# A graph-attention kernel: the search for a softmax threshold goes over from ratios to steps, row scaling by degree moves from a matmul to the eviction, and the written orders of five engines are redrawn

## The chip, the cores and the metric

The kernel runs on one core of a Trainium2 chip. The metric is the device time of one execution in microseconds (us). Five engines work side by side, each through its own instructions in order: PE (TensorE, matmul), DVE (VectorE), ACT (ScalarE), POOL (GpSimd) and SP (SyncE, which here issues the DMAs). They meet at semaphores.

## The reference, cut to what matters

`x` has 2048 rows of 512 float32 values; `adj` is 2048 x 2048, sparse, with positive weights and a full diagonal. Four graph layers follow each other; each adds its result to `x`. All that the change touches is the first, with h the rectified layer norm of x:

```python
h = jnp.maximum(_layernorm(x, axis=-1), 0.0)
S = adj + eye(n); R = S / clip(S.sum(axis=1, keepdims=True), 1e-12)
Xf, Xa = h, h
for s in range(2):
    logits = (Xa @ W1) @ W2 @ (Xa @ W3).T
    # A: of each row's softmax, the largest entries up to a mass of 0.9, renormalised
    A = top_p_softmax(logits, 0.9)
    Xf = R @ Xf
    Xa = A @ Xa
    Z = Z + (Xf @ U1[s] + Xa @ U2[s])
x = x + layernorm(h + Z) * gamma + beta
```

The three later layers (dense attention with a mask from adj, attention over an edge list, and an eight-head graph attention with an MLP) stand in functions that are the same before and after.

## The kernel before

**Tiles.** The 2048 rows are 16 tiles of 128 rows. `graph_phase` computes both steps (s = 0, 1). Its PSUM holds two banks sets: `psL` for the scores of a tile (128 x 2048), of which two are used in turn for the first six tiles of a step (the ramp) and one after that, and `psT` and `psS` for transposes and products, two banks each. Ten slots of `prob` hold the exponentials of ten tiles.

**The threshold search.** The mass of 0.9 is met by a bisection, 21 rounds for each tile. A round sums those entries of the row that are at least a trial value, compares the sum with 0.9 of the total, and moves the threshold. Tiles are given out in two ways. DVE takes four batches per step, `BATCHES` = tiles 1 to 4, 6 to 9, 11 to 13, and 15 alone (items `rnd:s.b` of its order, one per round; L632 to L672): one pass over 2048 columns per tile (L659), then small instructions for the batch. For batches of several tiles POOL multiplies out both possible next trials beside it (`hl`, L600, L601). ACT takes tiles 0, 5, 10 and 14 as lanes (items `S:s.i` and `R:s.i`, a Sign pass at L791 and a Relu pass at L795, and behind these five small ones, L796 to L802); in step 1 it also does the first 8 rounds of tile 15, and DVE the rest. The next trial comes from the last by a factor, one of two ratios by the outcome (`spread`, `middle`; for a batch of one tile a multiplication of `floor` by `up[k]` at L655 and a predicated copy at L672).

**What PE does.** For each tile: scores (`scores`, L960), then, once DVE has masked the row (`mask`, L682), 16 transposes (`tr`) and 16 products with the rows of Xa (`mm`, L1039), whose result is evicted (`xa`), turned (`turn`), and multiplied into keys and queries (`kq`) and output sums (`uy`, `ue`). Between them stand `B`, the products of h with U1[0] and U1[1] (L969), and `rel`, the products with adj: 16 matmuls for R (L991), one that adds the tile's own row by the identity, and one that adds an earlier sum `row_in` through a diagonal matrix `diag` of the degree (L985), since the eviction (`rele`) multiplies the whole by `inv_degree`. `diag` is made on ACT ahead of each `rel` (item `dg`, L878). The degree of a row is counted by ACT (`deg`, L737) as rows of adj arrive, and `inv` on DVE inverts all 16 tiles' degrees at once.

**The opening.** Four groups of four tiles: DVE normalises and rectifies them (L66), PE transposes (L924), ACT copies the transposes to `XT` (L746), PE multiplies by the key and query weights (L932), ACT copies out keys (L755) and queries (L756); the queries go to memory through two slots of `y_row`, so that groups 2 and 3 wait for the stores of 0 and 1.

**What sets the order.** PE, ACT, DVE, POOL and SP each follow a list written out in the file, the dictionary `ORDER`, item by item; `listed(engine)` reads it. An item such as `exp:0.3` issues that tile's instructions with the waits they need, and what stands behind it on its engine waits too. In the ramp of step 0 ACT's list reads `exp:0.0 deg:0.5 exp:0.1 S:0.0 R:0.0 exp:0.2 deg:0.6 exp:0.3 deg:0.7 S:0.0 R:0.0 exp:0.4 exp:0.5`. After `scores:s.5` PE goes on only when all six exponentials of the ramp are done, since B and rel use the second set of scores' banks. Tile 15 is the last of a step (`final`): step 1's scores need its keys, and so its mask, its transposes and `km`.

Of the kernel before, what the change touches and what calls it, by code (L numbers as in the profile page):

```python
# [17 lines left out]
BISECT_STEPS = 21  # L18

# [2251 lines left out]
```

## Time and profile before

| | us |
|---|---|
| Three runs | 2688.05, 2696.35, 2686.79 (median 2688.05) |
| Profiled execution, device time | 2683.22 |
| Its span from first to last instruction | 2681.4 |
| PE busy | 2493.2 (93%) |
| DVE busy | 2146.4 (80%) |
| ACT busy | 1564.2 (58%) |
| POOL busy | 415.7 (16%) |

The shares are means over the whole program. The stage with the change ends near 1564 us of the span; the shares within it stand in the first group of rows below. A row's time is the start of its first instruction, counted from the start of the span; "idle before" is how long the engine itself had nothing to run, and what released it.

### The profile page before, as it was taken

Reading aid. Unit: us, or ns where it says so; the run is one execution under the profiler, and the core shown is the slowest. Engines: PE = TensorE matmul, PEld = TensorE weight load, DVE = VectorE, ACT = ScalarE, POOL = GpSimd, SP = SyncE. Lnnn points to the kernel's source line nnn. Section 1 sums busy time; section 2 is a strip of 40 time slices with the busy share of each in tenths; the row PEclk is TensorE's granted clock in tenths of the full one; section 3 lists DMA queues with packets and bytes.
Section 4 is the critical chain, followed back from the end, with each engine's and each line's share of the span. In section 5 each row is a group of like instructions: output and inputs, shape, how many; then the busy total and the mean of one; then the engine's idle time right before and its main releaser. Section 6 shows DMA issues by size and latency. Waiting matters only on the chain. (4 is left out here: it accounts for less than half of the span.)

```text
span 2681.4 us, 23242 instructions
## 1 busy us (share of the span) xinstructions
PE 2493.2 (93%) x7936; PEld 1099.1 (41%) x7936; DVE 2146.4 (80%) x2433; ACT 1564.2 (58%) x2523; POOL 415.7 (16%) x276
## 2 busy tenths in 40 slices
PE   5899988989886999999999989999999998999999
PEld 2344444444442444444444444444444443222224
DVE  5899999999987999999999966355555556899883
ACT  6999999999429999997998321122222224021202
POOL 0222022245202212231355100000000000000000
PEclk8899999999997999999999999999999998999999
DMA  6413211101100342222221130322222321001202
GB/s 247 159 38 126 63 31 38 49 32 30 38 10 30 95 136 81 74 76 92 76 91 52 32 133 32 106 94 95 93 96 87 102 79 62 32 17 49 88 11 85
DMA packets 140845, 198.06 MB, mean 74 GB/s; under 512 B 14440, under 2 KB 88104, under 8 KB 135344
## 3 DMA queue, kind: packets, MB, share of 16 engines
q1 hardware_dynamic: 140720, 196.50, 22.7%
q8 instruction: 66, 1.08, 0.2%
q14 instruction: 59, 0.48, 0.1%
HBM read 149.76 MB, written 46.17 MB: 73 GB/s over the span
## 5 line engine op out<-in xcount | busy, mean ns | idle before, releaser
L659 DVE SCALAR_TENSOR_TENSOR g_junk<-g_prob,g_next_trial 128x2048 uint8<-128x2048 f32 x462 | 1094.3, 2369 | 15.5
L795 ACT ACTIVATE g_junk_act<-g_prob,g_neg_trial 128x2048 uint8<-128x2048 f32 x176 | 352.0, 2000 | 3.4
L791 ACT ACTIVATE g_junk_act<-g_prob,g_neg_trial 128x2048 uint8<-128x2048 f32 x176 | 352.1, 2001 | 2.1
L600 POOL TENSOR_SCALAR g_met_trial<-g_next_trial 128x4 f32<-128x4 f32 (+1 forms) x126 | 157.3, 1249 | 996.3 <-DVE g_next_trial L665 737.9
L1039 PE MATMUL g_psum<-g_B,g_late_room 128*128 128x512 f32 x512 | 233.5, 602 | 15.3 <-ACT g_late_room L712 10.4
L2164 PE MATMUL e_acc<-e_prob,Wh 128*64 128x512 f32 x1024 | 231.0, 601 | 12.7 <-DVE e_prob L2133 12.7
L2133 DVE SCALAR_TENSOR_TENSOR e_prob<-e_source,reach,edge 128x2048 f32<-128x2048 f32 (+1 forms) x128 | 225.0, 1811 | 20.7 <-PE e_acc L2164 11.1
L601 POOL TENSOR_SCALAR g_next_trial<-g_next_trial 128x4 f32<-128x4 f32 (+1 forms) x126 | 228.4, 1813 | 9.0
L991 PE MATMUL g_psum<-room,g_adj_T 128*128 128x512 f32 x512 | 222.9, 592 | 7.4 <-DMA g_adj_T<-in_adj_t_dram 7.4
L1499 PE MATMUL t_psO<-V,t_PT 128*128 128x512 f32 x512 | 228.0, 593 | 0.8 <-ACT t_PT L1390 0.8
L1480 PE MATMUL t_psL<-hT,Wh 128*128 128x512 f32 x512 | 222.5, 592 | 3.8 <-DVE room L1344 2.4
L1039 PE MATMUL g_psum<-room,g_late_room 128*128 128x512 f32 x480 | 219.7, 604 | 4.4 <-ACT g_late_room L717 4.3
L991 PE MATMUL g_psum<-g_B,g_adj_T 128*128 128x512 f32 x512 | 222.6, 592 | 0.2 <-DMA g_adj_T<-in_adj_t_dram 0.2
L991 PEld LDWEIGHTS g_psum<-room,g_adj_T 128*128 128x128 f32 x512 | 97.1, 190 | 130.5 <-issue 121.5
L1480 PEld LDWEIGHTS t_psL<-hT,Wh 128*128 128x128 f32 x512 | 97.0, 190 | 126.0 <-issue 122.7
L991 PEld LDWEIGHTS g_psum<-g_B,g_adj_T 128*128 128x128 f32 x512 | 97.2, 190 | 123.0 <-issue 122.0
L1039 PEld LDWEIGHTS g_psum<-g_B,g_late_room 128*128 128x128 f32 x512 | 95.2, 192 | 127.1 <-issue 107.2
L2164 PEld LDWEIGHTS e_acc<-e_prob,Wh 128*64 128x64 f32 x1024 | 70.6, 138 | 172.2 <-issue 158.1
L1323 DVE TENSOR_TENSOR t_x_rows<-t_x_rows,t_o_row 128x512 f32<-128x512 f32 x16 | 11.1, 692 | 161.6 <-ACT t_o_row L1427 161.6
L1499 PEld LDWEIGHTS t_psO<-V,t_PT 128*128 128x128 f32 x512 | 93.5, 190 | 101.0 <-issue 99.5
L1039 PEld LDWEIGHTS g_psum<-room,g_late_room 128*128 128x128 f32 x480 | 89.4, 194 | 108.6 <-issue 101.3
L1390 ACT COPY t_PT<-t_psT 128x512 f32<-128x512 f32 x64 | 37.3, 587 | 164.7 <-PE t_psT L1452 164.7
(241 smaller groups left out, 3264.2 us busy)
## 6 DMA issues: line engine op xcount, KB each, us to landing
g_adj_T<-in_adj_t_dram SPq DMA_DIRECT2D x256, 128.0 KB, 2.4
room<-in_adj_dram SPq DMA_DIRECT2D x16, 1024.0 KB, 8.1
room<-in_adj_t_dram SPq DMA_DIRECT2D x16, 1024.0 KB, 6.0
g_late_room<-in_adj_dram SPq DMA_DIRECT2D x12, 1024.0 KB, 5.3
y<-g_late_room SPq DMA_DIRECT2D x32, 256.0 KB, 2.6
g_row_in<-y SPq DMA_DIRECT2D x32, 256.0 KB, 2.9
x<-t_x_rows SPq DMA_DIRECT2D x32, 256.0 KB, 2.5
e_source<-src SPq DMA_DIRECT2D x6, 1024.0 KB, 6.3
```

Of the source, the lines that this page charges most:

```text
L600: nc.gpsimd.tensor_scalar(met_trial[:, k % 2, 0:w], next_trial[:, k % 2, 0:w], hi, None, ALU.mult).then_inc(choices_set, 1)
L601: nc.gpsimd.tensor_scalar(next_trial[:, (k + 1) % 2, 0:w], next_trial[:, k % 2, 0:w], lo, None, ALU.mult)\
L659: chain(nc.vector.scalar_tensor_tensor(out=junk[:, :], in0=row, scalar=at[:, m:m + 1], in1=row, op0=ALU.is_ge, op1=ALU.mult, accum_out=mas ...
L791: chain(nc.scalar.activation(junk_act[:, :], row, ACT.Sign, bias=neg_trial[:, :], accum_out=balance[:, :]))
L795: chain(nc.scalar.activation(junk_act[:, :], row, ACT.Relu, bias=neg_trial[:, :], accum_out=excess[:, :]))
L991: mm = nc.tensor.matmul(bank, adj_T[:, m % RING, jj, :], rows[:, j, :], start=False, stop=(j == NT - 1))
L1039: mm = nc.tensor.matmul(bank, turned, rows[:, j, :], start=(j == 0), stop=(j == NT - 1))
L1390: nc.scalar.copy(out, psT[turn % 2][0:out.shape[0], :]).then_inc(t_emptied, 1)
L1480: mm = nc.tensor.matmul(psL[:, c * 512:(c + 1) * 512], qT[:, k, i * P:(i + 1) * P], hT[:, k, c * 512:(c + 1) * 512], start=(k == 0), stop= ...
L1499: mm = nc.tensor.matmul(psO[:, :], PT[:, (j * CH + c) % 4, n * P:(n + 1) * P], V[:, m, :], start=(m == 0), stop=(m == NT - 1))
L2133: nc.vector.scalar_tensor_tensor(out=tile_of(q, j, e), in0=source_of(p, e)[:, lo:hi], scalar=reach[:, j, h:h + 1], in1=edge[:, j, lo:hi], ...
L2164: mm = nc.tensor.matmul(acc[use % RING][e * HID:(e + 1) * HID, :], head_rows(2 * p + e, j), tile_of(q, j, e)[:, c * C:(c + 1) * C], start= ...
```

## The change

Six edits, all in `graph_phase` and in `ORDER`:

- **Search by ratios, then by steps.** The first 8 of 21 rounds (`FINE_FROM`) stay as they were. From there on, ACT's lanes and DVE's batch of one tile move the trial by adding plus or minus a fixed step. Batches of several tiles keep the ratios for all 21 rounds. On ACT a fine round ends with one instruction (`neg_trial` from `reached`, a step and itself) where there were two (`factor`, then `neg_trial`). On DVE three small instructions (trial, met, predicated copy) become two (side, trial).
- **Tile 15 of step 0** gets its first 6 rounds on ACT (`S:0.15 R:0.15`), as tile 15 of step 1 had 8; that one has 7 now. DVE's rounds of tile 15 go from 21 to 15 in step 0 and from 13 to 14 in step 1.
- **Rows scaled by degree at eviction.** The evictions of B for step 0 and of `uy` multiply by the degree, so `rel` adds `row_in` through the identity; the 32 `dg` items and `diag` go. `inv` is split in two halves of eight tiles (`DEGREE_PART`), and the evictions wait for them.
- **Ramp exponentials ahead of lanes.** In ACT's list of both steps the ramp's exponentials stand before the first rounds. A small Exp ahead of the list brings the table load forward.
- **Opening.** DVE stores h unrectified; ACT's copies of its transposes are Relu instead of Copy; DVE rectifies the rows in place after the four groups. Queries are staged in four slots, with no wait for a store.
- **Orders redrawn.** All five lists are new around this: among others `uy:0.11` and `ue:0.11` move from before tile 15 to behind step 1's ramp, and scores of tiles 6 to 8 of step 0 come two `rel` earlier.

```diff
@@ ORDER, PE, before tile 15 of step 0 and in step 1's ramp @@
-tr:0.12.3 mm:0.12.2 mm:0.12.3 tr:0.13.0 tr:0.13.1 uy:0.11 turn:0.12 mm:0.13.0 kq:0.12 tr:0.13.2 mm:0.13.1 tr:0.13.3 mm:0.13.2
-mm:0.13.3 turn:0.13 ue:0.11 kq:0.13 tr:0.15.0 tr:0.15.1 km:0.15.0 km:0.15.1 tr:0.15.2 tr:0.15.3 km:0.15.2 km:0.15.3 scores:1.0
-scores:1.1 scores:1.2 scores:1.3 scores:1.4 scores:1.5 uy:0.14 ue:0.14 uy:0.12 ue:0.12 uy:0.13 ue:0.13 mm:0.15.0 mm:0.15.1
+tr:0.12.3 mm:0.12.2 mm:0.12.3 tr:0.13.0 tr:0.13.1 turn:0.12 mm:0.13.0 kq:0.12 tr:0.13.2 mm:0.13.1 tr:0.13.3 mm:0.13.2 mm:0.13.3
+turn:0.13 tr:0.15.0 tr:0.15.1 kq:0.13 km:0.15.0 km:0.15.1 tr:0.15.2 tr:0.15.3 km:0.15.2 km:0.15.3 scores:1.0 scores:1.1
+scores:1.2 scores:1.3 scores:1.4 scores:1.5 uy:0.14 ue:0.14 uy:0.11 ue:0.11 uy:0.12 ue:0.12 uy:0.13 ue:0.13 mm:0.15.0 mm:0.15.1
@@ ORDER, ACT, step 0's ramp @@
-deg:0.3 deg:0.4 exp:0.0 deg:0.5 exp:0.1 S:0.0 R:0.0 exp:0.2 deg:0.6 exp:0.3 deg:0.7 S:0.0 R:0.0 exp:0.4 exp:0.5 deg:0.8 deg:0.9
+deg:0.3 deg:0.4 exp:0.0 exp:0.1 exp:0.2 deg:0.5 exp:0.3 deg:0.6 exp:0.4 deg:0.7 exp:0.5 deg:0.8 S:0.0 Be:1.0 R:0.0 Be:0.0
+R:0.14 uee:0.9 S:0.15 uye:0.10 R:0.15 uee:0.10 S:0.15 R:0.15 pt:0.14.0 pt:0.14.1 S:0.15 R:0.15 pt:0.14.2 S:0.15 pt:0.14.3
+R:0.15 S:0.15 xa:0.14 R:0.15 xat:0.14 S:0.15 kqe:0.14 pt:0.11.0 pt:0.11.1 R:0.15 pt:0.11.2 pt:0.11.3 xa:0.11 pt:0.12.0
@@ ORDER, ACT, step 1's ramp @@
+xat:0.13 pt:0.15.0 pt:0.15.1 kqe:0.13 pt:0.15.2 pt:0.15.3 kqe:0.15 exp:1.0 exp:1.1 exp:1.2 exp:1.3 exp:1.4 S:1.0 exp:1.5 R:1.0
@@ graph_phase @@
+    FINE = BISECT_STEPS - FINE_FROM
+    FINE_WIDTH = math.exp(WIDTH / 2 ** FINE_FROM) - 1
+    raised = up[:FINE_FROM] + [1 + FINE_WIDTH / 2]
+    quarter = [FINE_WIDTH / 2 ** (n + 2) / raised[FINE_FROM] for n in range(FINE)]
+    step_values = quarter[:-1] + [-quarter[-1], quarter[-1] + 2.1e-6]
@@ vector @@
-                                 sqrt_asked, sqrt_done, g, relu=True, arrived=() if g else x_first_tile)
+                                 sqrt_asked, sqrt_done, g, relu=False, arrived=() if g else x_first_tile)
                 dve.sem_inc(h_ready, 1)
+            for g in range(G):
+                rows = X[:, g * T:(g + 1) * T, :]
+                dve.wait_ge(t_filled, (g + 1) * KT)
+                nc.vector.tensor_scalar(rows, rows, 0.0, None, ALU.max).then_inc(x_raised, 1)
...
-                    if not paired:
-                        chain(nc.vector.tensor_scalar(trial[:, 0:w], floor[:, 0:w], up[k], None, ALU.mult))
+                    if not paired and k <= FINE_FROM:
+                        chain(nc.vector.tensor_scalar(trial[:, 0:w], floor[:, 0:w], raised[k], None, ALU.mult))
+                    if not paired and k == FINE_FROM:
+                        chain(nc.vector.tensor_scalar(row_step[:, :], step_size[:, :], trial[:, 0:1], 2.0, ALU.mult, ALU.mult))
...
+                    if not paired and k >= FINE_FROM:
+                        last = k + 1 == BISECT_STEPS
+                        step = row_step[:, k - FINE_FROM:k - FINE_FROM + 1]
+                        chain(nc.vector.tensor_scalar(side[:, :], mass[:, 0:1], goal[:, 0:1], 0.5, ALU.is_lt if last else ALU.is_ge,
+                                                      ALU.subtract))
...
+                        chain(nc.vector.scalar_tensor_tensor(out=floor[:, 0:1] if last else trial[:, 0:1], in0=side[:, :], scalar=step,
+                                                             in1=trial[:, 0:1], op0=ALU.mult, op1=ALU.add))
+                        continue
...
-                    dve.wait_ge(degree_done, NT)
+                    dve.wait_ge(degree_done, (i + 1) * DEGREE_PART)
@@ scalar @@
-                    nc.scalar.copy(XT[:, k, part], psL[0][:, k * 512:(k + 1) * 512]).then_inc(t_emptied, 1)
+                    nc.scalar.activation(XT[:, k, part], psL[0][:, k * 512:(k + 1) * 512], ACT.Relu).then_inc(t_emptied, 1)
...
-                if g >= 2:
-                    act.wait_ge(q0_out[g % 2], 16)
...
-                nc.scalar.copy(y_row[A:2 * A, g % 2, :], psS[(1 + g) % 2][A:2 * A, :]).then_inc(q_staged, 1)
+                nc.scalar.copy(q_stage[A:2 * A, g, :], psS[(1 + g) % 2][A:2 * A, :]).then_inc(q_staged, 1)
...
+            chain(nc.scalar.activation(factor[:, :], n_column[:, :], ACT.Exp, scale=-1.0))
...
+                    if k >= FINE_FROM:
+                        chain(nc.scalar.activation(neg_trial[:, :], reached[:, :], ACT.Identity, scale=step, bias=neg_trial[:, :]))
+                        continue
...
-                    empty("uy", (s, i), y_room((what, s, i)))
+                    act.wait_ge(inverse_done, NT // DEGREE_PART)
+                    empty("uy", (s, i), y_room((what, s, i)), degree[:, i:i + 1])
...
-                elif what == "dg":
-                    act.wait_ge(inverse_done, 1)
-                    if related[s, i]:
-                        act.wait_ge(diag_used, related[s, i])
-                    nc.scalar.activation(diag[:, :], ident[:, :], ACT.Copy, scale=degree[:, i:i + 1]).then_inc(diag_made, 1)
...
-                        empty("B", (s, i), c_room((what, s, i)))
+                        act.wait_ge(inverse_done, i // DEGREE_PART + 1)
+                        empty("B", (s, i), c_room((what, s, i)), degree[:, i:i + 1])
@@ tensor @@
-                    pe.wait_ge(diag_made, related[s, i] + 1)
-                    nc.tensor.matmul(bank, diag[:, :], row_in[:, m % 2, :], start=False, stop=False).then_inc(diag_used, 1)
+                    nc.tensor.matmul(bank, ident[:, :], row_in[:, m % 2, :], start=False, stop=False)
```

## Rows read from the trace of the kernel before

**Rows 1.** Windows: start:end and length, busy us (instructions) by engine, granted clock, DMA.

```profile
0.00:46.00 46.00, 28.46 (x118) 17.44 (x120) 27.86 (x104) 25.82 (x43) 0.83 (x6) 1.00 0.77 277
46.00:83.20 37.20, 13.71 (x36) 4.24 (x33) 14.60 (x9) 32.61 (x42) 1.50 (x1) 0.65 0.46 163
83.20:300.00 216.80, 214.54 (x516) 93.06 (x516) 212.41 (x215) 208.22 (x323) 51.58 (x42) 0.99 0.29 97
300.00:703.50 403.50, 364.87 (x1056) 175.06 (x1055) 389.51 (x410) 379.07 (x614) 134.51 (x82) 0.96 0.14 42
703.50:794.00 90.50, 78.32 (x259) 40.09 (x259) 86.89 (x137) 17.92 (x38) 2.60 (x3) 0.94 0.02 8
794.00:839.70 45.70, 22.89 (x97) 12.18 (x97) 17.65 (x11) 35.01 (x51) 3.56 (x2) 0.72 0.04 10
839.70:1564.00 724.30, 690.45 (x1828) 315.08 (x1828) 692.24 (x753) 608.04 (x969) 218.19 (x140) 0.99 0.26 79
0.00:1564.00 1564.00, 1413.24 (x3904) 657.15 (x3904) 1441.14 (x1634) 1306.69 (x2076) 412.78 (x273) 0.96 0.23 74
```

**Rows 2.** Timeline of the opening: start, us, engine, line, operation [idle before <-releaser].

```profile
11.23 1.23 DVE L66 TENSOR_SCALAR room<-room 128x2048 f32<-128x2048 f32 x1
...
28.03 2.06 ACT L746 COPY g_prob<-g_psum 128x512 f32<-128x512 f32 x4 [0.27 <-PE g_psum L924]
...
35.42 1.19 ACT L755 COPY g_KK<-g_psum 64x512 f32<-64x512 f32 x2 [2.83 <-DMA q<-g_late_room]
...
42.99 3.27 PE L960 MATMUL g_psum<-g_KK,g_q_tile 64*128 64x512 f32 x14 [1.27 <-ACT g_KK L755]
```

**Rows 3.** Timeline of step 0's ramp: PE, ACT and DVE.

```profile
51.03 3.79 PE L960 MATMUL g_psum<-g_KK,g_kq_row 64*128 64x512 f32 x8 [4.34 <-ACT g_prob L780]
...
59.32 2.00 ACT L791 ACTIVATE g_junk_act<-g_prob,g_neg_trial 128x2048 uint8<-128x2048 f32 x1
...
81.64 2.35 DVE L659 SCALAR_TENSOR_TENSOR g_junk<-g_prob,g_next_trial 128x2048 uint8<-128x2048 f32 x1
...
83.20 1.22 PE L969 MATMUL g_psum<-g_U,g_prob 128*128 128x512 f32 x1 [9.88 <-ACT g_prob L780]
```

**Rows 4.** ACT: ends of rounds (timeline), and the diagonals by their line.

```profile
64.65 0.39 ACT L799 ACTIVATE g_factor<-g_reached,g_middle,g_spread 128x1 f32<-128x1 f32 x1
65.06 0.29 ACT L802 ACTIVATE g_neg_trial<-g_neg_trial,g_factor 128x1 f32<-128x1 f32 x1
...
693.71 0.29 ACT L804 ACTIVATE g_lane_floor<-g_neg_trial,g_factor 128x1 f32<-128x1 f32 x1
...
L878 ACT ACTIVATE g_diag<-ident,g_degree x32: 384/401/425, 144.2 to 1368.8; 128x128 f32<-128x128 f32 x32
```

**Rows 5.** Timeline of DVE: one round of tile 15, step 0.

```profile
729.66 2.35 DVE L659 SCALAR_TENSOR_TENSOR g_junk<-g_prob,g_trial 128x2048 uint8<-128x2048 f32 x1
...
732.05 0.16 DVE L661 TENSOR_TENSOR g_met<-g_mass,g_goal 128x1 int32<-128x1 f32 x1
732.25 0.22 DVE L672 COPY_PREDICATED_SCALAR g_floor<-g_met,g_trial 128x1 f32 x1
732.50 0.15 DVE L655 TENSOR_SCALAR g_trial<-g_floor 128x1 f32<-128x1 f32 x1
```

**Rows 6.** Timeline of PE and ACT: tile 15, step 1's ramp, the last tile.

```profile
759.36 3.60 PE L1076 MATMUL g_psum<-g_U,g_prob 128*128 128x512 f32 x8
...
793.98 1.97 PE L911 MATMUL g_psum<-ident,g_prob 128*128 128x128 f32 x8 [9.24 <-DVE g_prob L688]
...
806.90 1.97 ACT L780 ACTIVATE g_prob<-g_psum,g_neg_max 128x2048 f32<-128x2048 f32 x1 [4.17 <-DVE g_neg_max L630]
...
839.70 2.07 PE L1074 MATMUL g_psum<-room,ident 128*128 128x512 f32 x2 [8.91 <-ACT g_prob L780]
...
1546.10 1.04 PE L911 MATMUL g_psum<-ident,g_prob 128*128 128x128 f32 x8
```

**Rows 7.** Timeline of ACT: a table load in a later stage.

```profile
1771.04 1.28 ACT L72 ACT_TABLE_LOAD   x1
```

More of the change, by code:

```diff
@@ L18 @@
 BISECT_STEPS = 21
+DEGREE_PART = 8
+FINE_FROM = 8
 class Chain:
@@ L195 @@
+pt:1.13.1 je:1.3 pt:1.13.2 pt:1.13.3 xa:1.13 sq:1.0 pt:1.15.0 pt:1.15.1 pt:1.15.2 pt:1.15.3 sq:1.1 xa:1.15
 """,
     "DVE": """
-max:0.0 max:0.1 max:0.2 max:0.3 max:0.4 max:0.5 rnd:0.0 rnd:0.0 rnd:0.0 rnd:0.0 rnd:0.0 rnd:0.0 inv:0.0 rnd:0.0 rnd:0.0 rnd:0.0
-rnd:0.0 rnd:0.0 rnd:0.0 rnd:0.0 rnd:0.0 rnd:0.0 rnd:0.0 mask:0.0 rnd:0.0 max:0.6 rnd:0.0 max:0.7 rnd:0.0 rnd:0.0 max:0.8
-rnd:0.0 max:0.9 mask:0.1 mask:0.2 mask:0.3 mask:0.4 rnd:0.1 max:0.10 rnd:0.1 rnd:0.1 rnd:0.1 rnd:0.1 rnd:0.1 max:0.11 rnd:0.1
@@ new lines @@
+rnd:0.0 rnd:0.0 rnd:0.0 rnd:0.0 rnd:0.0 rnd:0.0 max:0.6 rnd:0.0 max:0.7 rnd:0.0 rnd:0.0 mask:0.0 rnd:0.0 max:0.8 rnd:0.0
+rnd:0.0 max:0.9 rnd:0.0 mask:0.1 mask:0.2 mask:0.3 mask:0.4 rnd:0.1 rnd:0.1 rnd:0.1 rnd:0.1 rnd:0.1 max:0.10 rnd:0.1 rnd:0.1
+max:0.11 rnd:0.1 mask:0.5 rnd:0.1 rnd:0.1 rnd:0.1 rnd:0.1 max:0.12 rnd:0.1 rnd:0.1 max:0.13 rnd:0.1 rnd:0.1 max:0.14 rnd:0.1
+rnd:0.1 rnd:0.1 rnd:0.1 rnd:0.1 mask:0.6 mask:0.7 mask:0.8 mask:0.9 mask:0.10 rnd:0.2 rnd:0.2 rnd:0.2 rnd:0.2 rnd:0.2 rnd:0.2
@@ L421, in xaT, with change @@
             return prob[:, slot, (n % 4) * 512:(n % 4 + 1) * 512].rearrange("p (k n) -> p k n", k=KT)
-        def change(k, sign=1.0):
-            hi = sign * (up[k + 1] if k + 1 < BISECT_STEPS else 1.0 - 2e-6)
+        def change(k):
+            hi = up[k + 1] if k + 1 < BISECT_STEPS else 1.0 - 2e-6
             return hi, hi / up[k]
@@ L612, in _ @@
             chain = Chain(dve, chain_s)
-            for k in range(BISECT_STEPS):
-                last = k + 1 == BISECT_STEPS
-                hi, lo = change(k, -1.0 if last else 1.0)
+            for k in range(FINE_FROM):
+                hi, lo = raised[k + 1], raised[k + 1] / raised[k]
                 nc.vector.memset(spread[:, k:k + 1], (hi - lo) / 2)
                 nc.vector.memset(middle[:, k:k + 1], (hi + lo) / 2)
+            for n, value in enumerate(step_values):
+                nc.vector.memset(step_size[:, n:n + 1], value)
             nc.vector.memset(n_column[:, :], float(N)).then_inc(columns_set, 1)
@@ L798, in _ @@
                     chain(nc.scalar.activation(reached[:, :], lack[:, :], ACT.Sign, scale=-0.5, bias=excess[:, :]))
+                    if k == FINE_FROM:
+                        chain(nc.scalar.activation(lane_step[:, :], step_size[:, :], ACT.Copy, scale=neg_trial[:, :]))
+                    step = lane_step[:, k - FINE_FROM:k - FINE_FROM + 1] if k >= FINE_FROM else None
+                    if k + 1 == BISECT_STEPS:
+                        chain(nc.scalar.activation(factor[:, :], neg_trial[:, :], ACT.Identity, scale=-1.0,
+                                                   bias=lane_step[:, FINE:FINE + 1]))
+                        nc.scalar.activation(lane_floor[:, n:n + 1], reached[:, :], ACT.Identity, scale=step, bias=factor[:, :])\
+                            .then_inc(floor_set, 1)
+                        continue
+                    if k >= FINE_FROM:
+                        chain(nc.scalar.activation(neg_trial[:, :], reached[:, :], ACT.Identity, scale=step, bias=neg_trial[:, :]))
+                        continue
                     chain(nc.scalar.activation(factor[:, :], reached[:, :], ACT.Identity, scale=spread[:, k:k + 1],
@@ L1033, in _ @@
                             pe.wait_ge(e_in, 16 * NT)
+                        if s == 0 and place[s, i] == 0:
+                            pe.wait_ge(x_raised, G)
                     bank = psS[s_turn[what, s, i] % 2]
```

246 lines of the change are left out of this document (123 added, 123 removed).

## The prediction

> **What bounds the kernel now.** Read the table of windows first [rows 1]. The span is 2681.4 us and the graph stage, the only code changed, ends at 1564; behind it nothing is touched, and I carry those 1117 us over. Within the graph stage PE is busy 1413.2 of 1564 us, so PE idles 150.8 us, and this is nearly all that a change without new PE work can return. Idle PE, window less busy, is 17.5 us to 46; 23.5 in the first ramp (46 to 83.2); 2.3 to 300; 38.6 to 703.5; 12.2 to 794; 22.8 in the second ramp (794 to 839.7); and 33.9 from there to the end. From 83.2 to 703.5 DVE and ACT are also busy over 93% of the time: three engines are near full together. Then read, in the timeline, who ends PE's waits: in the opening ACT itself waits 2.83 us on a store [rows 2]; in the first ramp PE waits on exponentials that stand behind search rounds of ACT [rows 3]; at 793.98 it waits 9.24 us for DVE's last search (tile 15), and at 839.70 8.91 us for the second ramp's last exponential [rows 6].
>
> **The base.** The profiled execution took 2683.2 us, 1.8 around its span; it lies 4.8 below the median of 2688.05. Gains are summed on the trace's clock and taken off the median.
>
> **1. Opening: -4.8 us.** DVE loses the rectifying of 1.23 us in each of four groups, ahead of the transposes [rows 2]; all four come back behind the loop, 4 x 1.23 = 4.9 us, while DVE has nothing to do (it waits for the first scores). ACT's copies of the transposes become Relu; the page has Relu and Sign of 2048 columns both at 2.00 us, so the function costs nothing there and I take nothing here. The four-slot staging removes ACT's 2.83 us. Then ACT sets the pace: copies 2.05, count of a row 2.1 (a pass of 2048 columns with its sum, as Sign's in rows 3), three KK/Q copies 1.8 (two are 1.19 [rows 2]), handoffs 0.3: 6.3 us a group. From the first transposes at 11.25 (1.4 earlier): first products end at 18.2, then PE's transposes and products alternate with ACT's copies to ends at 24.4, 30.6, 36.9; KK ends 38.1 and scores start at 38.2, against 42.99. Bounds: 2.5 (one group's 1.23 and little else) to 6 (plus all of the 2.83).
> The Trainium skill (ScalarE: Activation LUTs, Rules for kernel authors) says to put relu on VectorE, not ScalarE. Here ACT copies the tiles out of PSUM anyway, so the row of 2.06 us for four copies decides and the move adds nothing. The rival price is a table: in the page Relu runs between Exp and Sign, but no row has it right after Sqrt; if it needed a load of its own, 8 x 1.28 [rows 7] = 10.2 us would stand in the opening. The Trainium skill (same page, Table sets: the hidden batching unit) says that relu is in every set; by it that cost is zero. The warm-up Exp moves the one load (1.28) earlier on a busy ACT; I count it as zero, plus 0.3 for its instruction.
>
> **2. First ramp: -10.3 us.** Before, two whole rounds, each 6.0 us, stand between the six exponentials (59.32 [rows 3] to 65.35, where rows 4 end the first). After, they and five row counts (2.1 each) run in sequence. ACT: counts to 44.5; exp 0 and 1 (1.97 and 0.19 for the sum) to 48.8; scores 2 take 3.79 at the low clock, as now [rows 3]; then max 2.35 (a DVE pass like 81.64's), exp 2 ends 55.2; count, exp 3 to 59.5; count, exp 4 to 63.8; count, exp 5 to 68.1. B's products start there instead of 83.20, and DVE's search starts near 65.5 instead of 81.64. Together with step 1 that is -15.1. Bounds: 12 (two rounds taken out, but the slow clock and row loads eat the rest) to 18.
>
> **3. The first search stage: another -19.** Three chains must arrive at tile 15.
> DVE: from its first round at 81.64 to tile 15's scaled row at 793.98 is 712.3. It loses 6 of the 21 rounds of tile 15, and a round is 3.03 us (729.66 to 732.50 + 0.15 + 0.04 [rows 5]): -18.2. In the 13 fine rounds that stay, three small instructions (0.15, 0.16, 0.22, each with 0.03 to 0.04 behind it) become two. The new ones have no row; bounded by the small ones of rows 5 they take 0.30 to 0.50 together, mine 0.42 with gaps, so -0.2 each: -2.6, and the start of the fine part gives back 0.2. Work then ends at 65.5 + 712.3 - 20.6 = 757, if nothing waits.
> ACT: a fine round loses factor (0.39 + 0.02) and neg_trial (0.29 + 0.04) for one form of 0.39 + 0.03 [rows 4]: -0.32. Four lanes x 13 = 52 rounds: -16.6, plus 4 x 0.3 for the steps' scaling. Eleven `dg` at 0.40 [rows 4] go: -4.4. But the two rounds lifted out of the ramp (12.1, less 2.2 where a Sign now fills ACT's wait for the first product) are still to do. Lane 14 ended at 694 (the write of its floor [rows 4]). Now it ends at 68.1 + (694 - 83.2) + 10 - 15.4 - 4.4 = 669. Six rounds of tile 15 at 5.8 come behind it, mixed with evictions whose waits follow PE: I put their end at 710 to 715. DVE's third batch and its masks end near 710, so DVE waits up to 5 us: 15 rounds later (42.6) and 3.9 for mask and scaling, tile 15 is there at 757 to 762.
> PE: 784.7 was when PE had all else done before tile 15 (793.98 - 9.24). Shifted by 15.1: 769.6; ue and uy of tile 11, four and five matmuls at 3.60 for four [rows 6], 8.0 together, go behind the second ramp: 761.6; and the ACT's lighter queue gives back some of 40.9 us of waits: I take 4, about 758.
> All three come within 5 us of each other; I take 760, against 794: -34 in all, 19 of it here. Bounds here: 10 (ACT's six rounds finish late by 9) to 27.
> DVE's new waits: `inv:0.0` stands after one round and needs 8 row counts, done in the ramp; `inv:0.1` after five needs row 15, counted behind the twelfth B eviction at about 114 to 116, and DVE gets there at 116. `Be:0.0` and `Be:0.8` wait for these, and behind them on ACT stand lane 0 and every next eviction, for which PE's two banks wait. Cost 0, bound 4. The scale on 16 B and 16 uy evictions costs 0.1 each, hidden. On PE `diag` turns into `ident`: same matmul, nothing. SP issues the same 500 items, with scores' q loads ahead of some stores; POOL's halving pairs have the length of a DVE round to finish, nothing.
>
> **4. Second ramp: -11.** ACT ran nearly four rounds between exponentials, and PE waited 8.91 for the last [rows 6]. After, only one Sign (2.2, and 0.4 for its setup) stands ahead of the last. The first exponential starts at 806.90 [rows 6]; exp 0 and 1 end by 811.2. A bank's cycle is exp 2.0, scores 2 to 3.8, max 2.35, so with two banks exp 2, 3, 4 end at about 815.4, 818.4, 822.3 and exp 5 at 827 to 829, not 839.7. That is 11 to 12.6; I take 11, bounds 8 and 13.
>
> **5. Second search stage: 0 net.** Uy and ue of tile 11 add 8.0 us of PE. Against it: ACT loses 16.6 - 1.2 for fine rounds, 21 `dg` (8.4) and one round of tile 15 (6.0) but has 3.5 deferred rounds (21) to do: 9 us lighter. DVE has 14 fine rounds at 2.83 for 13 at 3.03: equal. PE turned to tile 15 at 1546.10 and had not waited [rows 6], so PE decides the end. PE's idle time here is 33.9 us; I give back 8, a quarter, as ACT's queue is lighter by so much. Bounds: -8 (none returned) to +10.
>
> **Sum:** 4.8 + 10.3 + 19 + 11 + 0 = 45: 2688 - 45 = **2643 us** (own range of this case 2630 to 2658).
>
> **Rivals.**
> *A. ACT keeps the gain.* The 12 and 21 us of rounds taken out of the ramps are only late, and PE waits behind them: from 300 to 703.5 PE idles 38.6 us while ACT is 94% busy [rows 1]. If part 3 gives only 9 (lane 15's rounds end late) and part 5 costs 8: 45 - 18 = 27, thus 2661. Against: ACT's total falls by about 30 us.
> *B. PE's waits close.* If half of 40.9 + 33.9 goes, not 12: another 25, thus 2618. Against: masks come from DVE, whose work in the paired batches is unchanged, and PE and DVE are within 10 us of each other at both stages' ends.
> *C. Slower: the clock.* PE's granted clock is 0.96 over the stage, 0.65 and 0.72 in the ramps after idling [rows 1]; the redrawn order may leave more and shorter waits where PE falls to the 1.2 GHz level. 1413 us of PE work at a mean of 0.91 would cost 1413 x (0.96/0.91 - 1) = 78: 2688 - 45 + 78 = 2721. It decides from a mean of 0.93 (45 lost). For it: 0.94 in a window with 12 us idle [rows 1]. Against: the ramps, the coldest windows, get shorter.
> *D. The change moves waits only:* ramps gain 26 but everything returns on DVE, whose paired rounds are the same; 2685.
>
> **How the numbers follow.** Forecast 55%, A 22%, B 13%, C 5%, D 5%. Below 0.5% (13 us) a difference can't be told here. Range 2618 to 2666: it takes in B and A; what is left out is C, D and the tails. Faster 0.91 (forecast, A, B and a sliver of D), same 0.05, slower 0.04.
>
> **What would show it.** Scores start near 38, no 2.83 us store wait, no table load between Sqrt and Relu (step 1). B starts at 68 and DVE's first pass at 65 to 66 (2). Tile 15's row is scaled near 760, DVE's 15 rounds last 42 to 43 and wait at most 5 us for ACT (3). The second ramp, from the tile 15 row to uy, lasts 33 to 37 instead of 45.7 (4). The graph stage ends 40 to 50 us earlier, PE idle falls from 151 to about 105 (5). Wrong it would be if lane 15's six rounds end far behind DVE's third batch, if PE's clock falls below 0.93, or if the waits on ACT between 300 and 700 grow by over 10 us.

## The result, and the profile after

The changed kernel takes 2658.68 us (median of 4 runs, 2657.24 to 2661.73), against 2691.11 us (2686.79 to 2696.35) for the kernel before on the same chip. The ratio is 0.9882, with a 95% interval of 0.9866 to 0.9898: 32.4 us faster. That is inside the range given, on the side forecast, and about 13 us short of the 45 forecast (2643 us); it lies by rival A's figure of 2661.

The windows of the kernel after, cut at the same events as those of before [rows 1] (columns as there: busy us by engine PE, PEld, DVE, ACT, POOL, then granted clock and DMA):

```profile
38.00:67.10 29.10, 15.43 (x49) 5.60 (x49) 17.09 (x11) 24.51 (x28) 3.09 (x2) 0.81 0.59 198
67.10:287.00 219.90, 218.36 (x520) 94.46 (x521) 213.46 (x216) 210.64 (x317) 46.19 (x41) 0.99 0.31 104
287.00:684.50 397.50, 362.07 (x1052) 174.50 (x1050) 379.67 (x401) 379.45 (x592) 120.39 (x79) 0.96 0.13 40
684.50:772.30 87.80, 73.18 (x232) 38.02 (x232) 76.28 (x105) 46.12 (x83) 9.69 (x6) 0.90 0.01 4
772.30:805.60 33.30, 19.68 (x105) 11.43 (x105) 17.87 (x11) 18.80 (x28) 4.05 (x2) 0.91 0.06 15
805.60:1536.70 731.10, 702.11 (x1846) 320.48 (x1846) 691.65 (x748) 602.43 (x924) 223.81 (x140) 0.98 0.25 79
0.00:1536.70 1536.70, 1416.46 (x3904) 660.60 (x3904) 1422.35 (x1579) 1303.93 (x2004) 407.91 (x273) 0.97 0.23 75
1536.70:2657.10 1120.40, 1083.81 (x4032) 443.50 (x4032) 705.17 (x800) 257.55 (x447) 2.92 (x3) 0.98 0.23 74
```

Subtract lengths, and the account of the profiled executions closes. The spans are 2681.4 and 2657.1, 24.3 apart:

| stretch | before | after | difference | forecast |
|---|---|---|---|---|
| start to B's first product | 83.2 | 67.1 | -16.1 | -15.1 |
| to PE's first transposes of tile 15 | 710.8 | 705.2 | -5.6 | -19 |
| second ramp | 45.7 | 33.3 | -12.4 | -11 |
| to the end of the graph stage | 724.3 | 731.1 | +6.8 | 0 |
| the code not touched | 1117.4 | 1120.4 | +3.0 | 0 |

The median gained 32.4 and the profiled spans 24.3, because the profiled execution of before took 2683.2 us, 8 below its median, while that of after, 2658.85, is at its median. The graph stage alone is 27.3 shorter, against 45 forecast. PE's idle time in the graph stage fell from 150.8 to 120.2 us (window less busy, last window but one); about 105 was forecast.

The timeline of the kernel after, at the places that the prediction named and where the new waits stand (start, us, engine, line, operation, idle before and its releaser):

```profile
15.13 0.60 ACT L773 ACTIVATE g_prob<-g_psum 128x512 f32<-128x512 f32 x1 [0.15 <-PE g_psum L959]
15.63 0.20 ACT L74 ACTIVATE g_rstd<-g_rstd 128x4 f32<-128x4 f32 x1
...
20.47 2.06 ACT L773 ACTIVATE g_prob<-g_psum 128x512 f32<-128x512 f32 x4
...
38.86 1.56 PE L995 MATMUL g_psum<-g_KK,g_q_tile 64*128 64x512 f32 x6 [1.27 <-ACT g_KK L780]
...
67.08 3.78 PE L1004 MATMUL g_psum<-g_U,g_prob 128*128 128x512 f32 x4 [5.89 <-ACT g_prob L806]
...
73.74 0.60 ACT L739 ACTIVATE g_B<-g_psum 128x512 f32<-128x512 f32 x1 [2.37 <-PE g_psum L1004]
...
678.01 0.39 ACT L831 ACTIVATE g_lane_floor<-g_reached,g_factor,g_lane_step 128x1 f32<-128x1 f32 x1
...
686.38 1.99 ACT L817 ACTIVATE g_junk_act<-g_prob,g_neg_trial 128x2048 uint8<-128x2048 f32 x1
688.50 2.00 ACT L821 ACTIVATE g_junk_act<-g_prob,g_neg_trial 128x2048 uint8<-128x2048 f32 x1
692.45 1.07 ACT L744 COPY g_late_room<-g_psum 128x512 f32<-128x512 f32 x2
693.08 5.89 PE L1075 MATMUL g_psum<-room,g_late_room 128*128 128x512 f32 x8 [7.48 <-ACT g_late_room L744]
714.67 0.13 DVE L654 TENSOR_SCALAR g_goal<-g_total 128x1 f32<-128x1 f32 x1
715.43 2.08 PE L1102 MATMUL g_psum<-g_prob,g_w 128*128 128x128 f32 x8 [3.76 <-ACT g_prob L744]
723.80 0.15 DVE L663 TENSOR_SCALAR g_floor<-g_lane_floor 128x1 f32<-128x1 f32 x1 [9.00 <-ACT g_lane_floor L842]
753.71 2.35 DVE L674 SCALAR_TENSOR_TENSOR g_junk<-g_prob,g_trial 128x2048 uint8<-128x2048 f32 x1
756.11 0.21 DVE L679 TENSOR_SCALAR g_side<-g_mass,g_goal 128x1 f32<-128x1 f32 x1
756.35 0.22 DVE L684 SCALAR_TENSOR_TENSOR g_trial<-g_side,g_row_step,g_trial 128x1 f32<-128x1 f32 x1
756.61 2.35 DVE L674 SCALAR_TENSOR_TENSOR g_junk<-g_prob,g_trial 128x2048 uint8<-128x2048 f32 x1
772.34 1.09 PE L946 MATMUL g_psum<-ident,g_prob 128*128 128x128 f32 x8 [0.49 <-DVE g_prob L714]
...
805.58 1.22 PE L1110 MATMUL g_psum<-room,ident 128*128 128x512 f32 x1 [6.86 <-ACT g_prob L806]
```

Three things are to be seen. The two starts (38.86 and 67.08) are where they were forecast. Tile 15's row arrives at 772.3, not 760, and PE's wait of 9.24 us for it [rows 6] is down to 0.49. And earlier there are new waits on ACT: PE waits 7.48 us at 693.08 for an eviction that stands behind a search round (the passes at 686.38 and 688.50), 3.76 at 715.43, and DVE waits 9.00 at 723.80 for the floor that ACT's six rounds of tile 15 produce. The line at 678.01 is the end of lane 14, behind which these six rounds start; the one at 714.67 is DVE's first instruction for tile 15.

### The profile page after: what moved, and what is told of

Same layout as the page of the kernel before. It is cut to its first block and busy times, and to the rows that moved or that the text cites. A ratio compares the mean times of both kernels' runs of the same rounds, so it can differ in the third digit from the quotient of the medians.

```text
span 2657.1 us, 23076 instructions
## 1 busy us (share of the span) xinstructions
PE 2500.3 (94%) x7936; PEld 1104.1 (42%) x7936; DVE 2127.5 (80%) x2378; ACT 1561.5 (59%) x2451; POOL 410.8 (15%) x276
## 5 line engine op out<-in xcount | busy, mean ns | idle before, releaser
L821 ACT ACTIVATE g_junk_act<-g_prob,g_neg_trial 128x2048 uint8<-128x2048 f32 x181 | 362.2, 2001 | 3.4
L817 ACT ACTIVATE g_junk_act<-g_prob,g_neg_trial 128x2048 uint8<-128x2048 f32 x181 | 362.3, 2002 | 2.8
L608 POOL TENSOR_SCALAR g_met_trial<-g_next_trial 128x4 f32<-128x4 f32 (+1 forms) x126 | 146.4, 1162 | 974.5 <-DVE g_next_trial L691 729.4
```

Source lines behind the costliest of these rows:

```text
L608: nc.gpsimd.tensor_scalar(met_trial[:, k % 2, 0:w], next_trial[:, k % 2, 0:w], hi, None, ALU.mult).then_inc(choices_set, 1)
L817: chain(nc.scalar.activation(junk_act[:, :], row, ACT.Sign, bias=neg_trial[:, :], accum_out=balance[:, :]))
L821: chain(nc.scalar.activation(junk_act[:, :], row, ACT.Relu, bias=neg_trial[:, :], accum_out=excess[:, :]))
```

## The experiments

"Arrival" is the time at which tile 15's scaled row of step 0 is there; "graph end" is the start of the first transposes behind the graph stage, as for all kernels below. Both are from profiled executions; a ratio is taken between runs on one chip. One profile places an event only to within some 3 us: e3 and c2 below have the same code up to the end of step 1, and their arrivals are 767.3 and 770.2. S and R are the two halves of a search round on ACT, `rnd` one on DVE.

| kernel | DVE's search starts | arrival | ramp 2 ends | graph end | rest | median | ratio to before (95%) |
|---|---|---|---|---|---|---|---|
| before | 81.64 | 793.9 | 839.7 | 1568.8 | 1112.7 | 2691.1 | |
| after | 63.87 | 772.3 | 805.6 | 1541.4 | 1115.7 | 2658.7 | 0.9882 [0.9866, 0.9898] |
| e1_tile15_on_dve | 64.38 | 780.2 | 814.1 | 1546.9 | 1116.0 | 2666.9 | 0.9920 [0.9899, 0.9941] |
| e2_evictions_first | 63.98 | 770.3 | 804.2 | 1538.8 | 1115.6 | 2658.8 | 0.9885 [0.9868, 0.9903] |
| e3_evictions_first_5 | 64.54 | 767.3 | 801.2 | 1536.2 | 1121.1 | 2656.8 | 0.9874 [0.9857, 0.9891] |
| a5_edits_old_orders | 64.49 | 772.9 | 806.0 | 1579.0 | 1119.7 | 2695.8 | 1.0016 [1.0005, 1.0028] |
| b1_opening_only | 77.70 | 789.5 | 835.3 | 1568.2 | 1116.6 | 2687.2 | 0.9982 [0.9971, 0.9993] |
| b2_steps_only | 82.11 | 787.9 | 833.7 | 1562.9 | 1112.8 | 2684.2 | 0.9976 [0.9966, 0.9985] |
| b3_degree_at_eviction | 82.84 | 796.7 | 842.5 | 1575.7 | 1118.0 | 2688.5 | 0.9992 [0.9980, 1.0005] |
| b4_ramp0_only | 68.39 | 789.4 | 835.4 | 1568.0 | 1112.5 | 2685.8 | 0.9977 [0.9967, 0.9987] |
| c1_turns_later | 64.54 | 800.3 | 834.1 | 1569.7 | 1118.3 | 2690.3 | 1.0000 [0.9991, 1.0009] |
| c2_sqrt_and_adds | 64.43 | 770.2 | 804.1 | 1537.7 | 1113.2 | 2653.9 | 0.9861 [0.9846, 0.9876] |
| c3_both | 65.44 | 801.6 | 835.7 | 1566.9 | 1117.2 | 2685.8 | 0.9980 [0.9969, 0.9990] |
| a6_masks_later | 64.15 | 773.1 | 808.1 | 1549.0 | 1115.9 | 2669.1 | 0.9919 [0.9903, 0.9934] |

### Who does tile 15's first rounds

```diff
-ACT: S:0.15 R:0.15   (all six pairs)
+DVE: rnd:0.3         (six more, 21 in all)
```

> The changed kernel with the six S:0.15 and R:0.15 rounds of step 0 taken out of ACT's order and given back to DVE (21 rnd:0.3). Theory (the six rounds stand in front of tile 14's evictions and cost PE 7.5 + 3.8 us of waits, and DVE 9 us): the two waits of PE at 693 and 715 vanish, DVE starts tile 15 at about 715 instead of 724, needs 61 us for 21 rounds instead of 43.5, so tile 15's row is scaled near 780 instead of 772 and PE waits some 15 us for it: 8 us slower than the changed kernel, about 2667. Rival (the rounds in the way cost more than they bring): as fast as the changed kernel or faster, 2650 to 2660.

Measured 2666.85 us, 8.2 above after. PE waits for DVE again, longer than before the change:

```profile
780.24 1.97 PE L945 MATMUL g_psum<-ident,g_prob 128*128 128x128 f32 x8 [17.04 <-DVE g_prob L713]
```

That is what the theory said. So the six rounds on ACT are worth 8 us in these orders: they take 18.2 us of work off DVE (six of 3.03), and its wait of 9.00 us for their result takes half of it back.

The second question is what their place among ACT's evictions costs:

```diff
 ACT, from uee:0.10 on (evictions ahead of the rounds)
-S:0.15 R:0.15 pt:0.14.0 pt:0.14.1 S:0.15 R:0.15 pt:0.14.2 S:0.15 pt:0.14.3 R:0.15
+pt:0.14.0 pt:0.14.1 S:0.15 R:0.15 pt:0.14.2 S:0.15 pt:0.14.3 R:0.15
-S:0.15 xa:0.14 R:0.15 xat:0.14 S:0.15 kqe:0.14 pt:0.11.0 pt:0.11.1 R:0.15
+S:0.15 R:0.15 xa:0.14 xat:0.14 S:0.15 kqe:0.14 pt:0.11.0 pt:0.11.1 R:0.15 S:0.15 R:0.15
```

> The changed kernel with one stretch of ACT's order redrawn: tile 14's copies pt:0.14 and its eviction xat:0.14 stand ahead of the rounds of tile 15 that they stood behind; still six rounds on ACT. Theory: PE's waits of 7.5 and 3.8 us shrink to under 2 each, so PE is ready for tile 15 some 9 us earlier, but DVE's 15 rounds still start at about 722 to 725 and end where they did, so PE waits at tile 15 instead: total within 2 us of the changed kernel. Rival (PE's own path set the stage's end): 6 to 9 us faster.

PE and DVE of that kernel at those places:

```profile
684.48 5.40 PE L1075 MATMUL g_psum<-room,g_late_room 128*128 128x512 f32 x8 [1.36 <-ACT g_late_room L744]
...
721.85 0.15 DVE L663 TENSOR_SCALAR g_floor<-g_lane_floor 128x1 f32<-128x1 f32 x1 [9.47 <-ACT g_lane_floor L842]
...
770.38 1.97 PE L946 MATMUL g_psum<-ident,g_prob 128*128 128x128 f32 x8 [2.65 <-DVE g_prob L714]
```

PE's 7.48 is down to 1.36 (the 3.76 gave way to waits of 4.49 and 2.61 on ACT at 705.5 and 722.3, which the theory did not have) and the time is the same (2658.82), as the theory said: PE is early and waits 2.65 at tile 15, since DVE's wait did not shrink. In this stretch it is the handover from ACT to DVE that binds. One round back to DVE tests that:

```diff
 e2, and ACT one pair S:0.15 R:0.15 fewer, the last pair inside the evictions
+DVE: rnd:0.3         (16 in all)
```

> As the run before, and five rounds of tile 15 on ACT, sixteen on DVE. Theory (both PE's waits and the start of DVE's tile 15 bound the stage): DVE starts tile 15 near 715 to 717, needs 46 us, its row is scaled near 765, PE is ready near 763: step 1 starts 6 us earlier than in the changed kernel, 2652. Rival (DVE's rounds bind more than ACT's): no change or 3 us slower.

```profile
715.76 0.16 DVE L663 TENSOR_SCALAR g_floor<-g_lane_floor 128x1 f32<-128x1 f32 x1 [2.87 <-ACT g_lane_floor L842]
...
767.34 1.97 PE L946 MATMUL g_psum<-ident,g_prob 128*128 128x128 f32 x8 [4.89 <-DVE g_prob L714]
```

DVE's wait falls by 6.6 and its work rises by one round. Arrival is 3.0 earlier than in e2 and 5.0 earlier than in after, and the graph end is 5.2 earlier than in after. The size is uncertain: c2, with the same code up to there, arrives only 2.1 earlier than after. The median moved by 1.9, which the intervals do not resolve; the 2652 of the theory was not reached. The untouched code took 5.4 longer in this profile (table, "rest").

### The edits with the old orders, and one by one

```diff
 before, plus all code edits of the change; ACT's ramps:
+deg:0.3 deg:0.4 exp:0.0 exp:0.1 exp:0.2 deg:0.5 exp:0.3 deg:0.6 exp:0.4 deg:0.7 exp:0.5 deg:0.8
+exp:1.0 exp:1.1 exp:1.2 exp:1.3 exp:1.4 S:1.0 exp:1.5 R:1.0
 the rounds displaced from the ramps stand at the end of their lanes;
 dg items dropped, inv:0.0 after one round and inv:0.1 after six; no other order changed
```

> The kernel before with all the edits in code (steps in the fine rounds, degree at the eviction, opening, exponentials ahead of lanes with the displaced rounds appended at the end of each step's lanes) but otherwise its old orders: DVE keeps all 21 rounds of tile 15 in step 0 and 13 in step 1, uy:0.11 and ue:0.11 stay before tile 15. Theory (the edits bring the opening and the ramps, and the redrawn orders little): the ramps' 16 and 11 us and DVE's 2.6 show, total 2660 to 2668. Rival (the gain needs the redrawn orders): 2675 to 2690.

2695.83 us, 37 slower than after: outside the theory's range and above the rival's. Up to the second ramp's end it equals after (806.0 and 805.6), although DVE does all 21 rounds of tile 15 here. The reason is how early DVE comes to tile 15, here and in e1, whose 21 rounds stand in the redrawn orders:

```profile
706.12 0.13 DVE L653 TENSOR_SCALAR g_goal<-g_total 128x1 f32<-128x1 f32 x1
...
713.36 0.13 DVE L653 TENSOR_SCALAR g_goal<-g_total 128x1 f32<-128x1 f32 x1
```

With the redrawn orders DVE comes there at 712.3 to 715.7 (after, e1, e2, e3, c2), with the old ones at 706.1 and 706.2 (a5, a6). In after it waits 9.3 us for scores and 2.1 for a row count on its way, in a5 at most 1.5 for scores and none for a row count. So in step 0 the redrawn orders cost about what ACT's six rounds bring: e1 arrives 7.3 later than a5, after 0.6 earlier. Which of the moves costs it was not run.

All of the difference in time is in step 1. DVE of that kernel:

```profile
944.22 2.35 DVE L707 SCALAR_TENSOR_TENSOR g_prob<-g_prob,g_lane_floor 128x2048 f32<-128x2048 f32 x1 [12.42 <-ACT g_lane_floor L830]
...
1096.17 2.35 DVE L707 SCALAR_TENSOR_TENSOR g_prob<-g_prob,g_lane_floor 128x2048 f32<-128x2048 f32 x1 [8.28 <-ACT g_lane_floor L830]
...
1274.52 2.35 DVE L707 SCALAR_TENSOR_TENSOR g_prob<-g_prob,g_lane_floor 128x2048 f32<-128x2048 f32 x1 [23.90 <-ACT g_lane_floor L830]
...
1438.63 2.35 DVE L707 SCALAR_TENSOR_TENSOR g_prob<-g_prob,g_lane_floor 128x2048 f32<-128x2048 f32 x1 [10.35 <-ACT g_lane_floor L830]
```

Exponentials ahead of the lanes end each of ACT's lanes later, and DVE's masks of those tiles (`mask:1.0`, `1.5`, `1.10`, `1.14`) stand in DVE's fixed order where the floors used to be ready: 55 us of waits, in the middle of its batches. If this is the cause, moving only these four must return most of it:

```diff
 a5, DVE's order:
 mask:1.0, mask:1.5, mask:1.14 each one round later; mask:1.10 behind mask:1.9
```

> The kernel before with all edits in code and old orders, and four masks of ACT's lanes in step 1 moved later in DVE's order: mask:1.0, mask:1.5 and mask:1.14 by one round, mask:1.10 behind mask:1.9. Theory (DVE waited 12.4 + 8.3 + 23.9 + 10.4 us at these four for ACT's lanes, which end later because their first rounds were displaced from the ramp): the waits fall to under 20 in all and the total from 2696 to 2670 to 2678. Rival (the loss in step 1 is PE's order and its adj loads): 2690 to 2697.

```profile
946.79 2.35 DVE L707 SCALAR_TENSOR_TENSOR g_prob<-g_prob,g_lane_floor 128x2048 f32<-128x2048 f32 x1 [2.15 <-ACT g_lane_floor L830]
...
1408.86 2.35 DVE L707 SCALAR_TENSOR_TENSOR g_prob<-g_prob,g_lane_floor 128x2048 f32<-128x2048 f32 x1 [4.82 <-ACT g_lane_floor L830]
...
1476.41 0.15 DVE L662 TENSOR_SCALAR g_floor<-g_lane_floor 128x1 f32<-128x1 f32 x1 [10.28 <-ACT g_lane_floor L841]
```

2669.07, 26.8 us below a5, by the place of four items (the theory gave 2670 to 2678). The four masks wait 8.7 us in all (`mask:1.5` 1.71, `mask:1.10` nothing). Against after 10 us are left; DVE's longest wait now is the one for lane 15's floor (10.28), but what it is worth was not run.

The opening's hunks alone, the fine steps' alone, the degree's alone, and the first ramp's line alone:

```diff
 b1: before, plus the opening's hunks only
 b2: before, plus the hunks for fine rounds by steps only
 b3: before, plus degree at eviction, dg out, inv split
 b4: before, plus the a5 line for ramp 0 and its two pairs at the lanes' end
```

> The kernel before with the opening's edits alone (rectifying on ACT's copies and later on DVE, four slots for the queries, the early Exp). Theory (4 to 5 us of the opening are real and nothing behind takes them back): scores start near 39 instead of 43, the whole 3 to 5 us shorter, 2686 to 2688. Rival (something behind the opening waits for the clock of another part, row loads or ACT's lanes): scores start earlier but B does not, total the same.

> The kernel before with the fine rounds by steps alone, all orders as they were. Theory (ACT's saved 0.32 us in 104 fine rounds are hidden but for the waits of PE behind ACT; DVE's 2.6 us of tile 15 in step 0 show at its end): 3 to 8 us shorter. Rival (nothing shows, since PE and the orders bind): within 2 us.

> The kernel before with the scaling by degree at the eviction alone: no dg, inv in two parts. Theory (32 x 0.4 us of ACT are gone, the evictions cost 0.1 more): 0 to 5 us shorter. Rival (the first B eviction now waits for DVE's inverse, behind its first round, and PE behind it): 2 to 5 us longer.

> The kernel before with ACT's order of step 0's ramp alone: exponentials first, the two displaced rounds at the end of step 0's lanes. Theory (the ramp's gain stays, as DVE's search starts earlier): B starts 10 to 12 us earlier and tile 15's row is scaled 10 us earlier, 2679 to 2682. Rival (ACT's lanes keep it: the displaced 12 us end later and DVE's masks wait for them): B earlier, but tile 15 within 3 us of 794, total the same.

By their ratios b1 gains 4.9 us and b2 6.5, as their theories said; b3 is not told from none, and b4 gains 6.2 although DVE's search starts 13.3 us and B's products 12 us earlier. For b4 the theory (tile 15 10 us earlier) and the rival (within 3) both missed: it is 4.5. By arrival the three gains are 4.4, 6.0 and 4.5. Where the rest of b4's ramp gain goes, on DVE:

```profile
235.00 2.35 DVE L681 SCALAR_TENSOR_TENSOR g_prob<-g_prob,g_lane_floor 128x2048 f32<-128x2048 f32 x1 [6.38 <-ACT g_lane_floor L803]
...
393.27 2.35 DVE L681 SCALAR_TENSOR_TENSOR g_prob<-g_prob,g_lane_floor 128x2048 f32<-128x2048 f32 x1 [2.43 <-ACT g_lane_floor L803]
...
696.56 2.35 DVE L681 SCALAR_TENSOR_TENSOR g_prob<-g_prob,g_lane_floor 128x2048 f32<-128x2048 f32 x1 [3.93 <-ACT g_lane_floor L803]
```

12.7 us of waits on lanes whose rounds were pushed back: rival A's mechanism, seen by itself, though DVE waits where the rival had PE wait. At the second ramp's end the single edits give -4.4 (b1), -6.0 (b2), +2.8 (b3) and -4.3 (b4), together -11.9; with the second ramp's -12.4 (not run alone; its size in after) -24.3. In a5, together, they give -33.7. These are single profiles (b2's is its fastest run, b3's and a5's are their second slowest), so some of the gap of 9 can be scatter. A likely reason for the rest is that b2's shorter lanes let b4's earlier start through: in a5 DVE waits 2.0 us for a lane in step 0, not 12.7. That pair was not run by itself.

### Further moves

```diff
 e3, PE's order, seven places like:
-turn:0.0 mm:0.1.0 kq:0.0 tr:0.1.2 mm:0.1.1
+mm:0.1.0 turn:0.0 tr:0.1.2 mm:0.1.1 kq:0.0
-turn:0.1 uy:0.0 kq:0.1
+uy:0.0 turn:0.1 kq:0.1
```

> The run with evictions first and five rounds of tile 15 on ACT, and in PE's order of step 0 seven turn items moved one item later (behind the next mm or uy), so that the eviction they wait for has 3 to 4 us more. Theory (PE's waits behind ACT in the first search stage, some 28 us on turn items, bind together with DVE): they halve, but DVE's search sets tile 15's time, so its row is scaled within 2 us of 767 and the total is 2653 to 2657. Rival (PE's waits alone bind): tile 15's row 8 us earlier or more, 2646 to 2650.

2690.3: theory and rival both missed, the theory by 33 us. In two of the places a `kq` moves back as well. One of the places, on PE in e3 (`turn:0.3`):

```profile
407.73 1.11 PE L946 MATMUL g_psum<-ident,g_late_room 128*128 128x128 f32 x4 [4.59 <-ACT g_late_room L739]
```

and on PE (`uy:0.2`, now ahead of it), ACT and DVE in c1:

```profile
419.36 2.05 PE L1110 MATMUL g_psum<-room,ident 128*128 128x512 f32 x2 [6.28 <-ACT g_late_room L739]
...
425.92 0.59 ACT L744 COPY g_late_room<-g_psum 128x512 f32<-128x512 f32 x1 [4.56 <-PE g_psum L946]
...
443.60 2.29 DVE L643 TENSOR_REDUCE g_neg_max<-g_psum 128x1 f32<-128x2048 f32 x1 [9.40 <-PE g_psum L995]
```

The item put ahead waits for ACT's eviction as `turn` did: `uy` 3.25, 6.28 and 4.67 us where `turn` waited 2.67, 4.59 and 2.39, and `mm:0.1.0` 6.45 where it waited 6.35. Then it delays `turn`, ACT waits 4.56 for that product with its rounds queued behind, and DVE waits 9.40 for scores (17.96 at the stage's end). The wait was not removed, only moved ahead of what others needed.

```diff
 e3, ACT: sq:1.0 moved from before pt:1.15.0 to before xa:1.13
     POOL: addo:1.10 moved behind the last hl:1.2
```

> The same base with two moves at the end of step 1: sq:1.0 ahead of xa:1.13 on ACT, addo:1.10 behind the last hl:1.2 on POOL. Theory: PE's wait of 1.98 us before its last tile goes, since table load and square root run while ACT is idle; DVE's 6 us wait on POOL goes but changes nothing, since PE has the later end; graph stage ends 2 us earlier. Rival for the POOL part (DVE binds the end): 6 to 8 us earlier.

> Both of these runs' moves on the same base: the theory's two effects add to 2 to 5 us, 2650 to 2655; against the kernel before 33 to 40 us faster. Rival: no difference from either alone.

Near the end of after, DVE waits 6.06 us for two small POOL instructions queued behind an add that waits for ACT, and PE waits 1.98 for an eviction:

```profile
1447.70 0.17 DVE L691 COPY_PREDICATED g_next_trial<-g_met,g_met_trial 128x3 f32<-128x3 int32 x1 [6.06 <-POOL g_next_trial L609]
...
1521.76 3.70 PE L1075 MATMUL g_psum<-g_B,g_late_room 128*128 128x512 f32 x8 [1.98 <-ACT g_late_room L744]
```

In c2 DVE's wait is gone, and at PE's place stands:

```profile
1518.09 1.13 PE L1075 MATMUL g_psum<-g_B,g_late_room 128*128 128x512 f32 x2 [0.46 <-ACT g_late_room L744]
```

It ran at 2653.88 us (2650.62 to 2656.47), 36.5 under before's 2690.39. All four runs lie below every run of after, but c2 holds e3's moves too, and its interval overlaps those of after and of e3. From arrival to graph end it takes 1.4 us less than e3; 2 was the theory. c3, which adds the same two moves to c1, shows them better: 4.5 us under c1, with intervals that do not overlap, and 4.1 less from arrival to graph end. c3's own 2650 to 2655 missed with c1's.

## Why the prediction was right or wrong, by its own steps

**1, opening (-4.8 forecast).** Scores start at 38.86 (38.2 forecast), -4.1; alone, b1 measured -3.9 there and -4.9 in the ratio. The staging removed the wait for a store [rows 2], and Relu evicts four tiles in 2.06 us as COPY did. Sqrt (L74, 15.63) stands between Relus (15.13, 20.47) and no table load is in that stretch, so the rival of 10.2 us didn't occur. The Trainium skill (ScalarE: Activation LUTs, Table sets: the hidden batching unit) says relu is in every set, and the trace agrees. The Trainium skill (same page, Rules for kernel authors) says to use VectorE, not ScalarE, for relu; here that would have kept 1.23 us a group on DVE ahead of the transposes.

**2, first ramp (-15.1 with step 1).** B at 67.08 (68.1), DVE at 63.87 (65.5): right, a microsecond better. `inv:0.1` waited 2.08 us on DVE (0 taken, 4 the bound).

**3, first search stage (-19): the step that failed.** It got -5.6; the bounds were 10 to 27. What failed first is the term "now it ends at 669" for ACT's lane 14. The prediction took 9.8 us off the lanes' way from B's first product to that floor. In sum nothing of it came: the floor's row stands 610.9 us behind B's first product (67.08 to 678.01), and before it stood 610.5 behind (83.20 to 693.71 [rows 4]). Three of its parts can be read. The wait for the first product, which a Sign was to fill, is there as before:

```profile
89.10 0.60 ACT L712 ACTIVATE g_B<-g_psum 128x512 f32<-128x512 f32 x1 [2.17 <-PE g_psum L969]
```

(before) and 2.37 at 73.74 (after). The 26 evictions that multiply by the degree take 0.69 us where they took 0.60, 2.4 in all on an engine that is busy 96% of the stretch, and were counted as hidden. ACT's waits for PE on the way rose from 6.4 to 9.2. The six rounds of tile 15 then took 45.8 us to DVE's start at 723.80, within the 41 to 46 allowed for them, evictions included. So their end, put at 710 to 715, was late almost wholly because they began late.

That made "DVE waits up to 5 us" fail: it waits 9.00. The work on DVE was nearly right: between B's start and tile 15 its busy time fell from 688.8 to 669.4 us, by 19.4 (20.6 forecast); a fine round is 2.90 us (753.71 to 756.61; 2.83 forecast; 3.03 [rows 5]). But its idle time rose from 22.0 to 35.8, by 13.8: 9.00 for the floor, 9.3 instead of 5.2 for scores, and the 2.08 of `inv:0.1`. The term "PE: I take 4 of waits back" failed too: 9.24 went and 7.48 + 3.76 came, and PE's idle time went from 53.1 to 51.6. e1 prices ACT's six rounds in these orders (8 us), e2 shows that the handover to DVE and not PE binds, and e3 that giving one round back helps by a few us. a5 shows what no step had: the redrawn orders themselves bring DVE to tile 15 some 7 us later, and take back what the six rounds give.

**4, second ramp (-11).** 33.3 us instead of 45.7: right, a microsecond better. PE still waits for the last exponential, 6.86 us (805.58) instead of 8.91.

**5, second search stage (0 net).** +6.8. `uy` and `ue` of tile 11 came as forecast and PE's busy time rose by 11.7 us (8.0 forecast; the granted clock is 0.98 instead of 0.99); of PE's 33.9 us of idle time only 4.9 came back, not 8. a5 and a6 show what the redrawn order does here: without it the stage takes 37 us longer, and the place of four masks alone returns 27 of them. The prediction priced the edits and did not price the order, which here kept a gain rather than made one.

**Code carried over.** +3.0 against 0 assumed, work and order the same; see the last section.

**The rivals.** A is close to what happened: it had 9 for part 3 and -8 for part 5, together 27 us; measured are 5.6, -6.8 and, for the graph stage, 27.3. It named lane 15's rounds ending late, and that is the sign of being wrong that came; but the price is paid by DVE's waits, and PE's idle time in the middle window is 35.4 us, not more than before's 38.6. B's closing of PE's waits is the opposite of what was seen. C, the clock below 0.93, did not come; the stage's mean rose from 0.96 to 0.97. D fails in after, but is nearly what a5 did.

**The range.** The time fell inside because the range took in rival A; the forecast's own sum lost 18 of its 45 us in the graph stage. That the medians differ by 32 and the profiles by 24 is luck of the base: the profile from which the steps were read was faster than any of before's four runs.

## What to carry to other kernels

Work lifted out of a ramp is not gone: follow it to the end of its lane, list every in-order consumer of that lane's result, and place that consumer by the new end; here four such items held 27 us. Before an instruction is moved past a waiting one, ask whether the one put ahead waits for the same event. DVE's work could be summed from rows to about a microsecond (19.4 measured, 20.6 forecast); ACT's lane could not (nothing came of 9.8), since a tenth of a microsecond on each eviction is not hidden on an engine that is 96% busy and waits do not close because one item is put before them. A handover between two such engines needs its own bound, wider than the wait that one hopes for. And a redrawn order needs a price of its own: the same edits under the old order show it, stage by stage.
